# Half of an output product moved into the next group's gather, with the gathered values ordered by columns

**Profile.** How to read it: one execution, slowest core, us unless ns; L and a number is a source line. 1 busy time by engine, 2 the same in 40 slices (tenths; PEclk the granted TensorE clock), 3 DMA queues, 4 the chain that set the end, 5 groups by cost and what they waited for, 6 DMA issues and landing times.

```text
span 446.1 us, 12810 instructions
## 1 busy us (share of the span) xinstructions
PE 356.4 (80%) x5592; PEld 305.7 (69%) x5592; DVE 291.3 (65%) x949; ACT 174.7 (39%) x327; POOL 37.7 (8%) x38
## 2 busy tenths in 40 slices
PE   5440794294899988996899979998999699978885
PEld 4230482263788767995797767987986589878785
DVE  2279546997574489899580799899726972746101
ACT  2351154292012286771203466940134566401520
POOL 7005104001000000060000000130000000000000
PEclk9675589596556998997559989995579899955999
DMA  8900100008918200099219000594090007914600
GB/s 261 343 1 0 47 1 1 1 0 330 243 25 130 62 3 1 17 388 196 46 28 164 2 3 2 199 287 109 4 190 2 3 3 291 254 51 89 107 1 24
DMA packets 75783, 43.61 MB, mean 98 GB/s; under 512 B 68944, under 2 KB 72528, under 8 KB 73424
## 3 DMA queue, kind: packets, MB, share of 16 engines
q1 hardware_dynamic: 74672, 41.21, 37.1%
q0 software_dynamic: 480, 1.57, 1.6%
q10 hardware_dynamic: 576, 0.01, 0.1%
HBM read 24.83 MB, written 1.18 MB: 58 GB/s over the span
## 4 chain that ended last, share of the span: by engine, by line
PE 69%; DVE 15%; issue 6%; DMA 4%; ACT 4%; SPq 1%; DVEq 0%; ACTq 0%
PE bank L1028 50%; PE bank L1199 13%; DVE sidx L784 3%; PE bank L1118 2%; PE bank L1180 2%; DMA oh_row<-oh_row 2%; DVE sval L779 2%; SPq L332 1%; DMA oh_row<-a_scratch 1%; DVE bb L760 1%; DMA wa<-attn_WT 1%; PE bank L1195 1%; DVE wcol L899 1%; DVE rstd L702 1%; DVE y L716 1%
## 5 line engine op out<-in xcount | busy, mean ns | idle before, releaser
L1028 PE MATMUL bank<-Z,oh_row 128*64 128x16 bf16 x3072 | 81.9, 204 | 20.7 <-issue 13.9
L1028 PEld LDWEIGHTS bank<-Z,oh_row 128*64 128x64 bf16 x3072 | 79.6, 149 | 26.8 <-issue 26.6
L1199 PE MATMUL bank<-ue,A 128*128 128x256 f32 x256 | 61.5, 388 | 0.0
L1199 PEld LDWEIGHTS bank<-ue,A 128*128 128x128 f32 x256 | 59.0, 307 | 2.5
L533 ACT CAST Z<-bank 128x512 bf16<-128x512 f32 x96 | 50.3, 598 | 21.8 <-PE bank L1028 16.7
L1028 PE MATMUL bank<-hT,deT 128*128 128x256 f32 x128 | 36.4, 411 | 13.6 <-DVE sidx L784 13.6
L1028 PEld LDWEIGHTS bank<-hT,deT 128*128 128x128 f32 x128 | 31.5, 306 | 16.2 <-issue 15.5
L1028 PE MATMUL bank<-aa,wup 128*128 128x256 f32 x128 | 38.1, 468 | 0.5 <-DVE aa L704 0.5
L1028 PEld LDWEIGHTS bank<-aa,wup 128*128 128x128 f32 x128 | 30.5, 242 | 7.1 <-issue 1.2
L899 DVE TENSOR_TENSOR wcol<-oh_col,w 64x1536 bf16<-64x1536 bf16 x32 | 30.4, 951 | 7.3 <-PE bank L1028 6.9
L864 DVE TENSOR_SCALAR oh_row<-oh_row,row_id 128x4096 bf16<-128x4096 bf16 x16 | 23.9, 1516 | 16.5 <-DMA oh_row<-a_scratch 16.4
(11 more groups left out here) (152 smaller groups left out, 530.4 us busy)
## 6 DMA issues: line engine op xcount, KB each, us to landing
oh_row<-a_scratch SPq DMA_DIRECT2D x16, 1024.0 KB, 7.7
ue<-up_embed SPq DMA_DIRECT2D x1, 2048.0 KB, 11.8
wup<-W_upT SPq DMA_DIRECT2D x1, 1024.0 KB, 7.5
deT<-down_embed_T SPq DMA_DIRECT2D x1, 1024.0 KB, 7.2
out<-AT SPq DMA_DIRECT2D x4, 256.0 KB, 3.4
xT<-xT_in POOLq DMA_DIRECT2D x3, 256.0 KB, 7.8
vT<-ctxT_in POOLq DMA_DIRECT2D x3, 256.0 KB, 8.1
wa<-attn_WT SPq DMA_DIRECT2D x1, 512.0 KB, 4.2
```

Of the source, the lines that this page charges most:

```text
L1028: return nc.tensor.matmul(out_, lhsT, rhs, start=start, stop=stop)
L1199: last = nc.tensor.matmul(ps_out[r][:, 0:D], A[:, r, b, :], ue[:, b, :], start=False, stop=b == NB - 1, skip_group_check=True)
```

**Starting point.**

| | before |
|---|---|
| time, median of 3 (range) | 445.69 us (445.33 to 446.03) |
| profiled execution: its time, its span | 447.92 us, 446.1 us |
| TensorE matmul busy | 356.4 us (80%) |
| VectorE busy | 291.3 us (65%) |
| ScalarE busy | 174.7 us (39%) |
| GpSimd busy | 37.7 us (8%) |
| mean granted TensorE clock | 0.795 |
| chain that ended last | PE 69%, DVE 15%, issue 6%, DMA 4%, ACT 4% |

**Computes.**

```python
# x, ctx_2048: (8, 128, 256) float32
gates, values = split(x @ W.T + b); hidden = associative_scan(sigmoid(gates), tanh(values))
x = layernorm(x + hidden)
x = layernorm(x + wkv(time_decay, time_first, x, ctx_2048))
h = silu(x @ W_up.T + b_up) @ W_down.T + b_down            # 256 -> 1024 -> 128
q = (h @ W_q.T).reshape(b, t, 2, 8, 64)
scores, idx = top_k(einsum(q, keys), 8)                    # two halves, 8 heads, 45 keys each
sc, pk = top_k(sums of the 8x8 pairs, 8)                   # 64 chosen experts per token
indices = take_along_axis(all_indices, pk)
z = einsum('btd,bthkd->bthk', h, down_embed[indices])
z = silu(z * softmax(sc))
out = einsum('bthk,bthkd->btd', z, up_embed[indices])
x = layernorm(x + out)
```

**Patch.** The output product of sequence 0 stays between the z steps. That of sequence 1 is put off into the next group's gather: the gather is cut into four pieces per quarter, with one product after each. The output norm and the store move a round later with it. The gather writes its accumulator by column, tokens innermost, instead of by token; VectorE's select then reads it in that order, and the sum over columns reads with a stride. Other parts move too: the key-value sums come after the first two one-hot quarters on VectorE, with the numerator on VectorE instead of GpSimd from group 2 on; column weights are built later; the transposing DMA of the first rows waits for all four one-hot quarters; loads of x and context are issued from the sync engine; attention comes after two of the spread steps; the banks of the gather are others.

```diff
-        zsel_own = sb("zsel", [P, QP, NB], F32)
+        zsel_own = sb("zsel", [P, NB, QP], F32)
...
-        ps_gather = (bank[6], bank[7], bank[2], bank[1])
+        ps_gather = (bank[3], bank[4], bank[2], bank[7])
...
-                    sp.wait_ge(s_ohr, g * NQ + n + 1)
+                    sp.wait_ge(s_ohr, g * NQ + NQ)
...
-                dve.wait_ge(s_num, g * 2 + 2)
+                if isinstance(g, int) and g < 2:
+                    dve.wait_ge(s_num, g * 2 + 2)
+                else:
+                    nc.vector.tensor_tensor(uk, ea[:, 0:W], aa[:, 0:W], ALU.mult)
+                    num_step(g, nc.vector.tensor_tensor(num, ea[:, W:2 * W], flat2(vT), ALU.mult))
+                    num_step(g, nc.vector.tensor_tensor(num, num, uk, ALU.add))
...
                 nc.vector.tensor_tensor(
-                    zsel[n % 2], ps_gather[n][:, :].rearrange("p (t b) -> p t b", b=NB),
-                    oh_col[:, :, n * QP:(n + 1) * QP].rearrange("p b t -> p t b"), ALU.mult).then_inc(s_gused, 1)
+                    zsel[n % 2], ps_gather[n][:, :].rearrange("p (b t) -> p b t", b=NB),
+                    oh_col[:, :, n * QP:(n + 1) * QP], ALU.mult).then_inc(s_gused, 1)
...
-                nc.vector.tensor_reduce(zs[:, n * QP:(n + 1) * QP], zsel[n % 2], AX_X,
+                nc.vector.tensor_reduce(zs[:, n * QP:(n + 1) * QP], zsel[n % 2].rearrange("p b t -> p t b"), AX_X,
                                         ALU.add).then_inc(s_gsum, 1)
...
# VectorE's round, second half
                 if ahead is not None:
+                    var(ahead, 0)
                     wkv1(ahead)
-                    wkv2(ahead)
                 row(mixers, 0)
                 row(mixers, 1)
                 if ahead is not None:
-                    wkv3(ahead)
+                    wkv2(ahead)
                 row(mixers, 2)
                 row(mixers, 3)
+                if ahead is not None:
+                    wkv3(ahead)
                 col(mixers)
...
# TensorE
+            def outp_rest(g, b):
+
+                if g >= 0:
+                    last = nc.tensor.matmul(ps_out[1][:, 0:D], A[:, 1, b, :], ue[:, b, :], start=False, stop=b == NB - 1,
+                                            skip_group_check=True)
+                    if b == NB - 1:
+                        last.then_inc(s_out, 1)
...
-                            last = mm(ps_gather[n][rows, i * NB:(i + 1) * NB], oh_row[:, t, rows],
+                            last = mm(ps_gather[n][rows, :].rearrange("p (b t) -> p t b", b=NB)[:, i, :], oh_row[:, t, rows],
                                       Z_of[part][:, t, r, :], part == 0, part == 2)
...
# TensorE's round
-                gather(experts, 0)
+                for n in range(2):
+                    for piece in range(PIECES):
+                        gather(experts, n, piece)
+                        outp_rest(experts - 1, n * PIECES + piece)
+                gather(experts, 2, 0)
+                outp_rest(experts - 1, 8)
                 mean(mixers, 1)
-                gather(experts, 1)
+                for piece in range(1, PIECES):
+                    gather(experts, 2, piece)
+                    outp_rest(experts - 1, 8 + piece)
+                gather(experts, 3, 0)
                 var(mixers, 1)
-                gather(experts, 2)
-                gather(experts, 3)
+                outp_rest(experts - 1, 12)
...
+                outp(experts, 0)
+                z_step(mixers, 4)
+                z_step(mixers, 5)
+                outp(experts, 1)
+                z_step(mixers, 6)
+                z_step(mixers, 7)
+                outp(experts, 2)
+                z_step(mixers, 8)
+                z_step(mixers, 9)
+                outp(experts, 3)
                 slots(mixers)
-                for i in range(7, 10):
-                    z_step(mixers, i)
-                    outp(experts, i - 2)
...
# after the last round
             for n in range(NQ):
-                gather(GROUPS - 1, n)
+                for piece in range(PIECES):
+                    gather(GROUPS - 1, n, piece)
+                    if n < 2:
+                        outp_rest(GROUPS - 2, 2 * (n * PIECES + piece))
+                        outp_rest(GROUPS - 2, 2 * (n * PIECES + piece) + 1)
```

More of the change, by code:

```diff
@@ L218, in decoder_kernel @@
         s_exp_step = sem("expert_vector_step")
+        s_out_step = sem("output_norm_step")
         s_y = sem("ln_input_ready")
@@ L257, in decoder_kernel @@
         s_kept_used = sem("kept_x2_used")
+        s_num_step = sem("numerator_vector_step")
         s_wkv_step = sem("wkv_vector_step")
@@ L310, in _, with next_x, next_ctx @@
                          up_embed.rearrange("(a b) d -> a (b d)", b=NB)).then_inc(s_w_up_embed, 16)
+            def next_x(g):
+                sp.wait_ge(s_y, g * 2 - 1 + BASE)
+                load_x(sp, g, s_x)
+            def next_ctx(g):
+                sp.wait_ge(s_y, g * 2 + BASE)
+                load_ctx(sp, g, s_ctx)
             def rows(g):
@@ L344, in one_round @@
                 turn_rows(experts, 3)
+                if not first_group(experts):
+                    store(experts - 1)
+                if ahead is not None and ahead + 1 < GROUPS:
+                    next_x(ahead + 1)
                 rows(mixers)
@@ L347, in one_round @@
                 turn_rows(mixers, 1)
-                store(experts)
+                if ahead is not None and ahead + 1 < GROUPS:
+                    next_ctx(ahead + 1)
+            next_x(1)
+            next_ctx(1)
+            next_x(2)
             rows(0)
@@ L353, in _ @@
             turn_rows(0, 1)
+            next_ctx(2)
             for g in range(GROUPS - 1):
@@ L358, in _ @@
             turn_rows(GROUPS - 1, 3)
+            store(GROUPS - 2)
             store(GROUPS - 1)
@@ L410, in wkv3 @@
                 nc.gpsimd.tensor_tensor(num, num, uk, ALU.add).then_inc(s_num, 1)
-            def one_round(experts, mixers, ahead):
-                if ahead is not None:
-                    wkv3(ahead)
[L417 to L422, removed]
             wkv3(0)
-            next_ctx(1)
-            next_x(2)
             wkv3(1)
-            next_ctx(2)
-            for g in range(GROUPS - 1):
-                one_round(g, g + 1, g + 2 if g + 2 < GROUPS else None)
         @block.scalar
@@ L472, in var, with silu_table @@
                 nc.scalar.activation(rstd[:, :], ps_ln[:, GT:2 * GT], ACT.Sqrt, bias=eps[:, 0:1]).then_inc(s_rstd, 1)
-                if n == 1 and not first_group(g):
-                    nc.scalar.activation(warm[:, 0:1], eps[:, 0:1], ACT.Silu)
+            def silu_table():
+                nc.scalar.activation(warm[:, 0:1], eps[:, 0:1], ACT.Silu)
             def uk_sum(g):
@@ L515, in score_weights, with indices @@
                 last.then_inc(s_score_w, 1)
-            def indices(g):
+            def indices(g, r):
                 _, _, index, _, _ = choice_of(g)
[L519 to L524, removed]
+                act.wait_ge(s_simused, g * PAR + r + 1)
+                for hf in range(HALVES):
+                    last = nc.scalar.copy(
+                        index[:, r * HALVES + hf].rearrange("p i (h k) -> p i h k", h=HEADS),
+                        sidx[:, r, hf].rearrange("p h i -> p i h").unsqueeze(3).broadcast_to([P, K8, HEADS, K8]))
                 last.then_inc(s_index, 1)
@@ L568, in turned, with out_stats @@
                                ps_turn[:, :].rearrange("p (t r b) -> p t r b", t=BANKP, r=PAR)).then_inc(s_ast, 1)
[L570 to L573, removed]
+            def out_stats(g):
+                act.wait_ge(s_vo, g * PAR + PAR)
+                nc.scalar.activation(vo[:, :], mv[:, :, 1], ACT.Sqrt, bias=eps[:, 0:1]).then_inc(s_ro, 1)
             def one_round(experts, mixers, ahead):
@@ L579, in one_round @@
                 var(mixers, 1)
+                if not first_group(experts):
+                    out_stats(experts - 1)
+                silu_table()
                 weigh(experts, 0)
+                up(mixers, 0)
                 weigh(experts, 1)
-                for n in range(4):
+                for n in range(1, 4):
                     up(mixers, n)
                 down(mixers)
+                spread(experts, 0)
+                spread(experts, 1)
                 if ahead is not None:
                     attn(ahead)
-                spread(experts, 0)
-                for n in range(1, 6):
+                turned(experts, 0)
+                for n in range(2, NBANK):
                     spread(experts, n)
                     turned(experts, n - 1)
-                indices(mixers)
-                spread(experts, 6)
-                turned(experts, 5)
+                    if n == 3:
+                        indices(mixers, 0)
+                    if n == 6:
+                        indices(mixers, 1)
+                turned(experts, NBANK - 1)
+                z_step(mixers, 0)
+                z_step(mixers, 1)
```

(150 more changed lines are left out.)

18 lines of the change are left out of this document (3 added, 15 removed).

**Effect.** Faster: a run takes 3.9% less time than it did.

The changed kernel takes 429.19 us (426.53 to 430.56) beside 445.86 us of the kernel before on the same chip: a ratio of 0.9613, 95% interval 0.9557 to 0.9669. It is 16.7 us faster. The profiled execution took 430.04 us, with a span of 427.8 us and a mean granted clock of 0.873 (0.795 before).

A forecast was written before the change was run, and what follows sets the result against it. TensorE was taken to bound the kernel, busy for 26.90 of the z steps' 27.08 us. Three rounds gain about 7 us each, the last gather loses some 3: 18 us, cut to 15 for waits, so 431 us, range 417 to 447.

The forecast's parts named there:

- That dense products hold the clock: In the gather: dense products between its pieces should hold the clock up, 768 products at 20.5 instead of 27 ns.
- the 2.3 us that were forecast: Up products behind the gather: at full clock they give back about 2.3 us, a quarter of 9.35.
- That the moved product adds 7.8 us to a gather and the clock gives 5 back: In the gather: 32 moved instructions add 7.8 us, and thin products at a higher clock give 5 us back.
- That the z steps lose 7 us in a round: Z steps: they fall to about 20 us, where ScalarE is busy for 19.76, 7 us off each of three rounds.
- That rows come sooner as a proviso: Ahead of the gather: the 7 us per round come only if VectorE has the one-hot rows sooner.
- a wait of the mean product inside the gather: Inside the gather: VectorE's numerator and later key-value sums hold the mean product up a little; 18 us becomes 15.
- The rival of the prediction: Three mixed gathers stay at 0.50, moved instructions take 15.6 us instead of 7.8: about 453 us; chance of slower 0.20.
- the tail: At the end of the kernel: the last gather loses some 3 us.
- The column order: Select on VectorE: column order shortens its work a little, off the path; no size given.

**Why the prediction was right.**

**The main cause.** The gather of thin products costs what TensorE's clock makes of it. The change lets TensorE enter the gathers of the second and third round without a wait, at full clock, and the dense output products between the pieces keep it there: both gathers and the up products behind them ran at 1.00, where the second gather before ran at 0.50 from its first stop on. So the 11.3 us of moved products left the second gather as long as it was (30.1 against 30.2 us), while the way to it got 8.8 us shorter. Three kernels with all else as changed show what that is worth. With the product put back between the z steps the kernel took 442.1 us, a ratio to the kernel before of 0.9914 instead of 0.9613: moving and mixing make some 13 of the 16.7 us. With the product moved, but in one block behind the gather, it took 445.9 us, no faster than before the change; of its loss 3.5 us in the second gather were a stop and a wait for VectorE beside the clock, and 4.0 us lay in the last gather and the tail (78.7 against 74.7 us). With the product mixed in, but the key-value sums ahead of the one-hot rows, so that TensorE waits 4.15 us, it took 452.0 us. So the mixing and the entry without a wait are both needed: either, taken away, cost the whole gain.

**That dense products hold the clock: right.** The second gather ran at 1.00 throughout; its products fell from 27 to 22 ns and the up products from 9.4 to 7.2 us, close to the 2.3 us that were forecast. The Trainium skill, "TensorE: Matmul & The Clock Gate", in its Part 1 on the clock gate, has the throttle as the default state, released by activity. The trace narrows that: with the wait of 4.15 us ahead, 22.8 us without a gap on TensorE, but mostly thin products, left the clock at 0.50.

**That the moved product adds 7.8 us to a gather and the clock gives 5 back: the second term held, the first was too small.** Two instructions of the product between thin pieces took mostly 0.74 us, and all 16 pairs 11.3 us instead of 7.8. The clock gave 5.2 us back in the second gather, 3.1 of them in the thin products (20.0 to 16.9 us) and the rest in the mean and variance products, which fell from 2.0 to 1.0 us each and were not counted. And the stops went, which the sum had left out: 6.2 us in the second gather (4.34 and 1.84) and 1.8 us in the third. The second gather came out level and the third 4.2 us longer, where 2.8 us was forecast for each before the up products.

**The stops.** Without products between the pieces the gather stops after stretches of 128 products, each with a weight load, so 256 instructions. The Trainium skill, "Runtime: NRT & Kernel Launch", in the section "Instruction fetch mechanics", says that instructions come in blocks of 256, which agrees, and that this is hidden, which does not if the stops are these fetches: they were up to 4.34 us long. That they are fetches is read from the 256 alone. They were not the cause of the low clock. With the transposing DMA held back in the kernel before, the stop of 4.34 us was 0.52 us, the clock fell to 0.50 all the same, 0.2 us ahead of the stop, and the kernel took 447.5 us.

**That the z steps lose 7 us in a round: right in size, wrong in place.** They went from 27.1 to 23.3 us only; the spread and turn stage ahead of them lost more, 5.3 us (22.4 to 17.1), where two spread steps now stand ahead of the attention product and two small products were moved on into the z steps; no run parts these two. From the end of the scores to the gather it is 9.1 us (49.4 to 40.4).

**That rows come sooner as a proviso: right, but priced far too low.** The prediction counted waits on VectorE as a few microseconds: it took 3 us off for a wait of the mean product inside the gather, and that wait did not come (TensorE was busy in all 30.1 us of the second gather). A wait ahead of the gather costs itself and then the clock: 4.15 us of wait made the gather 7.7 us longer (37.8 against 30.1). The rival of the prediction, a clock that stays at 0.50 through three mixed gathers, was given 453 us, and the kernel with that wait took 452.0 us, but the nearness is in part luck. The 453 us are close to the forecast of 431 with the moved products taken twice as long, so they kept what a full clock gives back elsewhere; and in the kernel measured only two gathers were slow, each for some 23 of 37 us. What decides between the two outcomes is 3.1 us of VectorE work ahead of the first one-hot quarter, with the 1.9 us that VectorE waits for its input.

**What was missed.** The lead-in, which the prediction put at nothing: its new order brought the first gather 6.0 us forward, and alone, in the kernel before, it made the kernel 1.2% faster (441.4 us; a ratio of 0.9879, interval 0.9833 to 0.9924). And the tail: from the last gather to the end 12.2 us were given back where 3 were forecast. The chain of waits of the kernel after shows most of it:

```profile
380.35 4.88 SPq L344
385.33 5.44 SPq L344
390.82 2.47 DMA out<-AT
394.00 1.12 PE bank L1213 x4
```

The store of the third group is issued behind the two transposing transfers on the same queue, and ScalarE may write the tile that it reads only when it has landed; TensorE's first turn waits 8.6 us for that. In the kernel before, the same turn follows its spread without a wait. This is read from the traces alone; no run moved the store. By the starts of the stages the three rounds gained 8.8, 11.4 and 4.2 us where 7 each were forecast, so 24.4 instead of 21. With the 6.0 us of the lead-in and the 3 us of the wait that did not come, that is 12.4 us better than forecast, and the tail is 9.2 us worse. Most of these misses cancel (3.2 us are left between the two profiled executions), so 431 us came closer to 429.2 than its terms deserved.

**The column order: no gain.** It was to shorten VectorE's work a little. The select fell from 1.03 to 0.69 us, but the strided sum rose from 0.69 to 1.05 us. The thin products did not change with it: at full clock, unmixed, they took 20.5 ns in the kernel before (3.39 us for 165) and with the product put back (3.34 us for 163).

**What to carry to other kernels.**

Where many small products run at the low clock, try dense work that is there anyway between them, in pieces; in a block behind them the same work brought nothing here. Then look at how the stage is entered: a wait of 4.15 us ahead of it lost the clock for the next 23 us, so the engine that releases it must have only what is needed ahead of the release. A change made of several parts is best priced by taking one out at a time: here two of them were each worth the whole, and a third, the order of the lead-in, gained by itself.

**What the hardware showed that was not expected.**

- Mixed products held a full clock but did not raise a low one: the same sequence of 48 thin products and one dense product ran for 30.1 us at 1.00 after no wait, and for 22.8 us at 0.50 after a wait of 4.15 us. A full clock at the entry is not enough: in the next gather of that second kernel the clock was still at 1.00 after the same wait and fell 0.7 us into the gather.
- The thin gather alone lost the full clock some 3 to 9 us after its start: 3.2 us with the transposing DMA held back, while TensorE ran without a gap; 5.4 us with the products in a block behind it; 9.0 us with the product put back between the z steps. Yet in the last gather of the changed kernel, behind mixed pieces, unmixed products ran for another 9 us at 1.00. What sets the moment stays open.
- The dense product is dearer between thin ones: 0.74 us for a pair of instructions, from its start to that of the next piece, against 0.44 us in runs of eight (1.78 us), both at full clock.
